# A decoder layer: bias columns on VectorE, sums in another order, and fewer adds from PSUM

### Which function is being tuned?

```python
x = x + attn(layernorm(x))      # softmax(q) @ (softmax(k).T @ v) @ Wo + bo, layernorm
# xattn, on f = layernorm(x):
h   = tanh(txt @ Ws + (f @ W)[:, :, None] + b)      # L x T x D for each batch
rho = h @ w + (1 - q_mask) * -1e30
a   = softmax(rho) @ txt
x   = x + tanh(a @ Wcw.T + bcw) * f + tanh(a @ Wcb.T + bcb)
# ffn, on g = layernorm(x); top-2 of g @ gate_w + gate_b, probs = softmax of the two
y_e = silu(((g @ w1 + b1) * (g @ w2 + b2)) @ wg + bg) @ w3 + b3
x   = x + sum over the two chosen experts of probs * y_e
```

### Which lines change?

Five things are changed. The copy of batch 1's transposed queries goes from ahead of all adds to group 2, and the preparation of the text mask goes behind the query maximum. The adds from PSUM are those of groups 11 to 13, not 11 to 15, which leaves eight of fourteen. For batch 1 the overflow bias columns are made by DVE from the columns it already has, with a one-hot of the owner on all partitions, three multiplies and a reduction, in place of the six matmuls and a copy; the transposes of `we` move ahead of the tile's last matmuls. The three partial sums of batch 1 have a semaphore each, and the first PSUM sum is added ahead of the second partial sum.

```diff
 def from_psum(g):
-    return GROUPS + 11 <= g < GROUPS + 16
+    return GROUPS + 11 <= g < GROUPS + 14
...
-attention_dve = {(6, 2): [5], ...}
+attention_dve = {(2, 0): ["qE"], (6, 2): [5], ...}
...
-chain_pe = [{0: [0], 5: [6], 6: [9], 8: [10]}, {5: [7], 8: [11]}, {8: [12]}]
+chain_pe = [{0: [0], 5: [6], 6: [9], 8: [11]}, {5: [7]}, {8: [12]}]
-chain_dve = [{..., 8: [10, 11], 9: [12]}, {..., 7: ["we", "owner"]}]
+chain_dve = [{..., 8: ["over_cols", 11], 9: [12]}, {..., 7: ["we", "owner"]}]
...
 # DVE, stage "owner" (last_tile, passed, owner_f now on P partitions, not E)
+if b == 0:
+    nc.vector.tensor_scalar(owns[:], owner_f[0:E, :], row_f[:], None, ALU.is_equal)
+else:
+    link(nc.vector.tensor_tensor(owns_all[:], expert_id[:].unsqueeze(1).broadcast_to([P, OVER, E]),
+                                 owner_f[:].unsqueeze(2).broadcast_to([P, OVER, E]), ALU.is_equal))
+if stage == "over_cols":
+    for r in range(3):
+        last = nc.vector.tensor_tensor(
+            over_parts[:, r], cols[:, r * E * FC:(r + 1) * E * FC].rearrange("p (e c) -> p c e", c=FC)
+            .unsqueeze(2).broadcast_to([P, FC, OVER, E]),
+            owns_all[:].unsqueeze(1).broadcast_to([P, FC, OVER, E]), ALU.mult)
+    link(last)
+    nc.vector.tensor_reduce(over_cols[:, b].rearrange("p r k -> p (r k)"),
+                            over_parts[:].rearrange("p r c k e -> p (r c k) e"), X, ALU.add)
...
 # DVE, add_last_sums
-dve.wait_ge(sums_in[b], 16 * (SUMS[b] - 1))
-for i in more:
-    link(nc.vector.tensor_tensor(rows_of, rows_of, sum_rows(b, i), ALU.add))
-for j in range(LAST):
-    dve.wait_ge(t["sum"], j + 1)
-    ...
-dve.wait_ge(last_sum_in, 16)
+dve.wait_ge(sum_in[first], 16)
+dve.wait_ge(t["sum"], 1)
+link(nc.vector.tensor_tensor(rows_of, rows_of, tile_sums[0], ALU.add))
+dve.wait_ge(sum_in[second], 16)
+link(nc.vector.tensor_tensor(rows_of, rows_of, sum_rows(b, second), ALU.add))
+dve.wait_ge(t["sum"], 2)
+link(nc.vector.tensor_tensor(rows_of, rows_of, tile_sums[1], ALU.add))
+dve.wait_ge(t["sum"], 3)
+link(nc.vector.tensor_tensor(rows_of, rows_of, tile_sums[2], ALU.add))
+dve.wait_ge(sum_in[late], 16)
...
-dve.wait_ge(mask_in, 16)        # ahead of stage 1 of batch 0's attention
-for b in range(B):
-    ...
 if stage == "q":
     ...
+    dve.wait_ge(mask_in, 16)
+    for b in range(B):
+        ...
...
     attention(1, "C")
-    attention(1, "qE")
```

More of the change, by code:

```diff
@@ L207, in decoder_layer_program @@
         beyond = sb("beyond", [P, C, E])
-        last_tile = sb("last_tile", [E, E])
-        passed = sb("passed", [E, OVER, E])
-        owner_f = sb("owner_f", [E, OVER])
+        last_tile = sb("last_tile", [P, E])
+        passed = sb("passed", [P, OVER, E])
+        owner_f = sb("owner_f", [P, OVER])
         owner = sb("owner", [1, B, OVER], I32)
-        owns = sb("owns", [E, B, OVER])
+        owns = sb("owns", [E, OVER])
+        owns_all = sb("owns_all", [P, OVER, E])
+        over_parts = sb("over_parts", [P, 3, FC, OVER, E])
         over_cols = sb("over_cols", [P, B, 3 * FC, OVER])
@@ L245, in decoder_layer_program @@
         combined = [[sem(f"combined{b}_{i}") for i in range(SUMS[b])] for b in range(B)]
-        sums_in = [sem(f"sums_in{b}") for b in range(B)]
-        last_sum_in = sem("last_sum_in")
+        sums_in = sem("sums_in")
+        sum_in = [sem(f"sum_in{i}") for i in range(SUMS[B - 1])]
         over_w_in = [[sem(f"over_w_in{b}_{k}") for k in range(OVER)] for b in range(B)]
@@ L306, in decoder_layer_program @@
         attention_pe = {0: [5], 11: [8], 13: [9]}
-        attention_dve = {(6, 2): [5], (9, 1): [6], (12, 1): [7], (14, 0): [8], (15, 1): ["h1T"], (18, 0): [9]}
+        attention_dve = {(2, 0): ["qE"], (6, 2): [5], (9, 1): [6], (12, 1): [7], (14, 0): [8], (15, 1): ["h1T"], (18, 0): [9]}
         N0 = GROUPS
@@ L328, in decoder_layer_program @@
         SPLIT = 3
-        chain_pe = [{0: [0], 5: [6], 6: [9], 8: [10]}, {5: [7], 8: [11]}, {8: [12]}]
+        chain_pe = [{0: [0], 5: [6], 6: [9], 8: [11]}, {5: [7]}, {8: [12]}]
         chain_act = [{1: [1], 6: [7]}, {}, {2: [3]}]
-        chain_dve = [{2: ["sums"], 3: [4], 5: [5], 6: [7, "used"], 8: [10, 11], 9: [12]},
+        chain_dve = [{2: ["sums"], 3: [4], 5: [5], 6: [7, "used"], 8: ["over_cols", 11], 9: [12]},
                      {0: ["max"], 1: [2], 3: ["stats"], 5: [6], 6: [8, 9, "slots"], 7: ["we", "owner"]}]
@@ L399, in copy_weights @@
             def copy_weights(b, k):
-                sp.wait_ge(v["owner"], 2 * (b + 1))
+                sp.wait_ge(v["owner"], 2 + b)
                 e = sp.value_load(owner[0:1, b, k:k + 1], min_val=0, max_val=E - 1)
@@ L408, in load_sums @@
                 for i in sums_in_turn(b):
-                    last = b + 1 == B and i == sums_in_turn(b)[-1]
                     sp.wait_ge(combined[b][i], 16 * len(range(i, SUMMED[b], SUMS[b])))
                     sp.dma_start(sum_rows(b, i), total[b][i][0:L].rearrange("(c p) d -> p c d", p=P))\
-                        .then_inc(last_sum_in if last else sums_in[b], 16)
+                        .then_inc(sum_in[i] if b + 1 == B else sums_in, 16)
             def store_rows(b):
@@ L812, in cross_end @@
                     pe.wait_ge(v["slot"], b + 1)
-                    pe.wait_ge(v["over_cols"], b + 1)
+                    if b == 0:
+                        pe.wait_ge(v["over_cols"], 1)
                     for c in range(C):
@@ L831, in over_bias @@
                     mm = nc.tensor.matmul(R[:, 2 * P + r * OVER:2 * P + (r + 1) * OVER],
-                                          bias_rows[:, r * P:(r + 1) * P], owns[:, b, :], start=True, stop=True)
+                                          bias_rows[:, r * P:(r + 1) * P], owns[:], start=True, stop=True)
                 mm.then_inc(t["over_cols"], 1)
@@ L961, in chain_steps @@
                 for stage in chain_pe[part].get(n, []):
[L962 to L965, removed]
+                    cross_end(1, stage)
             def tile_sum(n):
@@ L1227, in cross_end @@
                 if stage == "owner":
-                    link(nc.vector.tensor_tensor(last_tile[:], first_tile[0:E, :], tiles_e[0:E, :], ALU.add))
+                    link(nc.vector.tensor_tensor(last_tile[:], first_tile[:], tiles_e[:], ALU.add))
                     link(nc.vector.tensor_tensor(
-                        passed[:], last_tile[:].unsqueeze(1).broadcast_to([E, OVER, E]),
-                        tile_f[0:E, :].unsqueeze(2).broadcast_to([E, OVER, E]), ALU.is_le))
+                        passed[:], last_tile[:].unsqueeze(1).broadcast_to([P, OVER, E]),
+                        tile_f[:].unsqueeze(2).broadcast_to([P, OVER, E]), ALU.is_le))
                     link(nc.vector.tensor_reduce(owner_f[:], passed[:], X, ALU.add))
@@ L1234, in cross_end @@
                     nc.vector.tensor_copy(owner[:, b, :], owner_f[0:1, :]).then_inc(v["owner"], 1)
-                    nc.vector.tensor_scalar(owns[:, b, :], owner_f[:], row_f[:], None, ALU.is_equal)\
-                        .then_inc(v["owner"], 1)
+                    if b == 0:
+                        nc.vector.tensor_scalar(owns[:], owner_f[0:E, :], row_f[:], None, ALU.is_equal)\
+                            .then_inc(v["owner"], 1)
+                    else:
[9 more added lines that the diff above has]
+                    nc.vector.tensor_reduce(over_cols[:, b].rearrange("p r k -> p (r k)"),
+                                            over_parts[:].rearrange("p r c k e -> p (r c k) e"), X, ALU.add)\
+                        .then_inc(v["over_cols"], 1)
                 if stage == 11:
@@ L1262, in add_sums @@
             def add_sums(b):
-                dve.wait_ge(sums_in[b], 16 * SUMS[b])
+                dve.wait_ge(sums_in, 16 * SUMS[b])
                 for i in range(1, SUMS[b]):
@@ L1271, in add_last_sums @@
             def add_last_sums(b):
-                first, *more, late = sums_in_turn(b)
+                first, second, late = sums_in_turn(b)
                 rows_of = sum_rows(b, first)
-                dve.wait_ge(sums_in[b], 16 * (SUMS[b] - 1))
-                for i in more:
-                    link(nc.vector.tensor_tensor(rows_of, rows_of, sum_rows(b, i), ALU.add))
-                for j in range(LAST):
-                    dve.wait_ge(t["sum"], j + 1)
-                    tile_sum = sum_bank[j][:, :].rearrange("p (c d) -> p c d", c=C)
-                    link(nc.vector.tensor_tensor(rows_of, rows_of, tile_sum, ALU.add))
-                dve.wait_ge(last_sum_in, 16)
+                tile_sums = [sum_bank[j][:, :].rearrange("p (c d) -> p c d", c=C) for j in range(LAST)]
+                dve.wait_ge(sum_in[first], 16)
[8 more added lines that the diff above has]
+                dve.wait_ge(sum_in[late], 16)
                 for half in (slice(0, HALF), slice(HALF, C)):
@@ L1322, in _ @@
             full = (QT - 1) * Q4
-            dve.wait_ge(mask_in, 16)
-            for b in range(B):
[L1325 to L1330, removed]
```

(8 more changed lines are left out.)

### What does the profiler show before the change?

The page is one execution under the profiler, slowest core; times in us unless marked ns, Lnnn a source line. Parts: engine busy times, 40 slices in busy tenths (PEclk is TensorE's granted clock), DMA queues, the critical chain, the costliest instruction groups (busy, mean ns, idle before and its releaser), DMA issues.

```text
span 204.5 us, 3810 instructions
## 1 busy us (share of the span) xinstructions
PE 166.1 (81%) x1240; PEld 115.6 (57%) x1240; DVE 143.7 (70%) x507; ACT 140.0 (68%) x266; POOL 79.4 (39%) x86
## 2 busy tenths in 40 slices
PE   7778999575885474893886978998999999999990
PEld 7467773100210110520134568887999999999980
DVE  1778899999799999469996388877643333437515
ACT  2141469999999979996989567576365666665530
POOL 3386320202000002105720015856788672888810
PEclk9999999889699998569589999999999999999998
DMA  4497999930000000000116169932159999634563
GB/s 116 128 312 211 294 304 285 281 103 2 0 0 0 0 3 0 0 0 28 52 38 187 51 251 363 325 33 36 55 170 298 369 375 221 105 31 65 57 139 89
DMA packets 33121, 27.49 MB, mean 134 GB/s; under 512 B 2239, under 2 KB 31037, under 8 KB 33101
## 3 DMA queue, kind: packets, MB, share of 16 engines
q1 hardware_dynamic: 27677, 23.92, 37.2%
q0 software_dynamic: 4576, 2.93, 10.8%
q10 hardware_dynamic: 848, 0.39, 0.7%
HBM read 10.41 MB, written 7.65 MB: 88 GB/s over the span
## 4 chain that ended last, share of the span: by engine, by line
PE 42%; DVE 32%; ACT 15%; DMA 5%; issue 3%; POOL 1%; DVEq 0%; ACTq 0%
PE bank L870 11%; PE bank L860 11%; DVE ring L1115 11%; ACT ring L617 9%; PE bank L881 5%; PE bank L775 5%; PE bank L711 5%; DVE ring L1112 5%; ACT ring L609 3%; DMA total<-shared 2%; DVE stats L1009 2%; DMA shared<-in_x_dram 2%; DMA hrow<-total 1%; PE bank L797 1%; PE bank L821 1%
## 5 line engine op out<-in xcount | busy, mean ns | idle before, releaser
L775 PE MATMUL bank<-ring,w_pad 128*32 128x512 f32 x308 | 48.8, 708 | 19.5 <-ACT ring L617 19.4
L617 ACT ACTIVATE ring<-ring 128x1536 f32<-128x1536 f32 (+2 forms) x38 | 56.5, 1494 | 3.1 <-DVE ring L1112 1.8
L523 POOL DMA_INDIRECT total<-shared x27 | 42.6, 1576 | 20.0 <-ACT shared L672 10.0
L1115 DVE TENSOR_SCALAR ring<-FT,txtT 128x512 f32<-128x512 f32 x102 | 41.8, 478 | 0.0
L775 PEld LDWEIGHTS bank<-ring,w_pad 128*32 128x32 f32 x308 | 7.4, 116 | 49.8 <-ACT ring L617 45.4
L454 POOL TENSOR_TENSOR rstd<-var_eps,minus_half 128x4 f32<-128x4 f32 x7 | 7.5, 1078 | 59.1 <-DVE var_eps L1014 59.1
L609 ACT ACTIVATE ring<-FT,txtT 128x512 f32<-128x512 f32 x38 | 26.5, 709 | 0.0
L1313 DVE COPY hT<-bank 128x128 f32<-128x128 f32 x30 | 8.6, 287 | 24.8 <-PE bank L711 24.6
L511 POOL DMA_INDIRECT sent<-hrow,slot x16 | 15.6, 978 | 15.9 <-DVE slot L1226 11.6
L870 PE MATMUL bank<-shared,wall 128*128 128x128 f32 x128 | 17.2, 277 | 0.7 <-DVE shared L1304 0.7
L860 PE MATMUL bank<-hT,wall 128*128 128x128 f32 x128 | 17.0, 276 | 0.0
(11 more groups left out here) (204 smaller groups left out, 268.8 us busy)
## 6 DMA issues: line engine op xcount, KB each, us to landing
ring<-wall SPq DMA_DIRECT2D x14, 640.0 KB, 5.6
wall<-in_L_ffn_w_dram SPq DMA_DIRECT2D x24, 128.0 KB, 3.5
wall<-in_L_ffn_wg_dram SPq DMA_DIRECT2D x8, 256.0 KB, 3.9
sent<-pad_row SPq DMA_DIRECT2D x2, 975.0 KB, 7.9
total<-pad_row SPq DMA_DIRECT2D x5, 320.0 KB, 5.0
shared<-sent SPq DMA_DIRECT2D x2, 780.0 KB, 5.9
hrow<-total SPq DMA_DIRECT2D x4, 256.0 KB, 3.1
shared<-in_x_dram SPq DMA_DIRECT2D x2, 256.0 KB, 3.2
```

The lines of the kernel that those rows point to most:

```text
L523: nc.gpsimd.indirect_dma_start(out=total[b][side], out_offset=bass.IndirectOffsetOnAxis(ap=hs[:, b, i, TOK:TOK + 1].bitcast(U32), axis=0), ...
L617: last = nc.scalar.activation(ring[:, slot, 0:n - by_act, :], ring[:, slot, 0:n - by_act, :], ACT.Tanh)
L775: mm = nc.tensor.matmul(bank[7][q * QW:(q + 1) * QW, :], w_pad[:, QW - 1 - row:2 * QW - 1 - row], ring[:, slot, i, :], start=(row == 0), s ...
L1115: ins = nc.vector.tensor_scalar(ring[:, slot, i, :], FT[:, b, :], txtT[:, b * T + t0 + i:b * T + t0 + i + 1], None, ALU.add)
```

### How long did it take before?

| | |
|---|---|
| time, median of 3 (lowest, highest) | 205.79 us (205.67, 207.14) |
| profiled execution: its own time, span | 206.2 us, 204.5 us |
| busy: PE, DVE, ACT, POOL | 81%, 70%, 68%, 39% |
| chain that ended last: PE, DVE, ACT, DMA | 42%, 32%, 15%, 5% |
| adds from `FT` (L1115): number, mean, six in a row | 102, 478 ns, 2.45 us |
| adds from PSUM (L1112): fourteen in a row | 9.30 us |
| last row scatter of batch 0 (POOL L511) | 102.91 us, for 0.96 us |
| first long tanh (ACT L617) of the text groups | 31.09 us |
| sums of the tail: from PSUM (L1281, three) | 2.13 us |

### What happened to the run time?

Slower: a run takes 2.4% more time than it did.

The kernel got slower. The median of six runs is 210.16 us (207.86 to 213.89) against 205.73 us of the kernel before (204.20 to 207.14), a ratio of 1.0244 with a 95% interval of 1.0189 to 1.0298.

What follows compares the result with a forecast made beforehand. The prediction saw no single limit and priced each part where it acts: 0.6 + 0.6 + 1.2 + 0.5 = 2.9 us saved, giving 202.9 us as likeliest, with a range of 201.6 to 205.0 us.

Steps and rivals of the forecast that it cites:

- four gains: Start of batch 0's text groups 0.6 us, batch 0's end 0.6, batch 1's routing 1.2, tail 0.5: together 2.9 us.
- the six adds: Batch 0's end: 0.66 us each from PSUM, 0.41 from SBUF, 1.5 us of DVE time; 0.6 us passes on.
- strongest way to slower: Batch 0's end: adds from SBUF hold GpSimd's scatter 2.5 us, rows land at 111.2 us, kernel ends at about 206.3 us.
- The moved query copy: Start of batch 0's text groups: DVE's copy moved behind group 1 frees about 0.6 us, then ACT sets the pace.
- The moved mask work: Start of batch 0's text groups: frees next to nothing, since the query maximum waits for its matmuls anyway.
- The bias columns: Batch 1's routing: six matmuls, 1.50 us of PE, replaced by about 1.3 us of DVE operations; gain 1.2 us.
- PE follows PE to the end: Batch 1's routing: from the bias matmuls on, PE waits on PE until the end; 1.2 us of gain counted.
- The tail: End of kernel: a 0.71 us sum from PSUM moves ahead of the second partial sum's arrival; gain 0.5 us.
- the limit: Tail: the last partial sum, loaded about 198 us and some 3 us on the way, limits the gain to 0.5 us.

### Why was the prediction wrong?

The prediction was 202.9 us, a sum of four gains, with a chance of 5% for slower by over 1%. Measured were 210.16 us, 2.4% slower.

**The main cause: fewer adds from PSUM let DVE's adds from SBUF run into POOL's scatter and hold it.** With the one line that makes five PSUM groups three, and nothing else, the kernel took 211.74 us against 203.80 on the same chip, and even its fastest run took 208.23. The changed kernel with that line undone was level with the kernel before by the ratio (1.0032, 0.9987 to 1.0077), though its median over all runs stayed above (206.63 us). In the changed trace one scatter instruction takes 4.98 us instead of 0.96, beside ten fast adds in near succession; the rows land 4.6 us later, and PE waits 6.4 us for them. With the later of those adds read from a second PSUM copy, no scatter instruction took over 1.23 us, and two runs took 204.7 us, two 208.5. The Trainium skill, "SBUF — State Buffer", section "Who interferes with whom", says that VectorE in a two-port mode, which `tensor_scalar` can enter, and GpSimd lock a shared pair of ports against each other, and that transfers issued by GpSimd starve for their descriptors meanwhile. The traces agree in who holds whom (0.41 us an add and a held scatter from SBUF, 0.66 us and no hold from PSUM); the page has the lock last for one instruction, and here a scatter instruction was held across ten of them.

**The step that failed is the counting of the six adds as freed time.** The prediction priced 1.5 us of DVE time, for six adds moved from PSUM to SBUF, and let 0.6 us of it pass on. Nothing passed: PE's expert tiles hung on the scattered rows, which had been ready only 0.9 us before DVE's last adds let the first copy of them start, and these rows came 4.6 us later. The hold did appear, as the prediction's strongest way to slower, but sized as the six moved adds (2.5 us), which gave 206.3 us, less than 1% slower. That had the wrong adds: the six moved ones cost the scatter only 0.3 us. Those behind them, from SBUF before as well, came 1.6 us earlier and met the scatter, which had just ended when they ran before (it ended at 103.87 us, they began at 104.08).

**A cost that was not in the sum: PE's clock.** In the profiled run the stretch from the first copy of transposed expert rows to the end of batch 1's scores took 11.25 us instead of 7.53, at a granted clock of 0.66 in the window from 114 to 126 us instead of 1.00; it had fallen to 0.50 of full, the 1.2 GHz level, in PE's idle wait. With 50 transposes of the identity put into that wait the clock stayed at 1.00, the stretch took 7.55 us and the kernel 208.68 us; 28, which left 3 us idle, did not keep it in the profiled run. The profiled run is not alone in this: the mean granted clock was 0.906 to 0.931 in the six runs of the changed kernel, 0.940 to 0.958 in the four with 50 transposes. So 2.05% (1.0122 to 1.0287) stay with the late rows when the clock is kept, the rest of the change included. How much the clock adds to the 2.44% is not resolved, since these intervals overlap and the clock also fell in a run without the wait.

**The moved query copy: right, and given back.** Predicted were 0.6 us for taking DVE's copy from ahead of the first adds. With the mask work at its old place, the first long tanh came 0.54 us earlier than before. In the change it came 0.58 us later.

**The moved mask work: taken as next to nothing, and it cost about 1 us or more.** Behind the query maximum it meets POOL's addition of 128x512, and one or two operations of 0.22 us take up to 1.3 us. The first long tanh came at 30.55 us with neither of the two slowed, at 31.35 to 31.67 us in the three profiled runs with one and at 33.67 and 33.90 us in the two with both, where PE's steps in between took longer too. Undoing this move, with the five groups back, moved the ratio from 1.0032 to 0.9938 (each against the kernel before on its own chip), about 1%, though the intervals just overlap.

**The bias columns: right where they act, lost behind.** Predicted were 1.2 us of the 1.5 us of PE that the six small matmuls took, on the premise that PE follows PE to the end. PE's lag shrank by 1.5 us, from 7.6 to 6.07, so DVE's new work (1.14 us) cost nothing there. But the end did not follow PE. From the traces: POOL adds batch 1's tiles nearly back to back, one each 1.86 us, from when the start rows of batch 1 are stored. That store stands in SP's queue behind the load of batch 1's scattered rows, whose scatter stood ahead of the six matmuls already (it starts 7.6 us later, 147.76 instead of 140.17), and behind weight copies: it was issued 6.7 us later than before (170.81 instead of 164.13), and POOL's first add behind it came 8.6 us later (180.98 instead of 172.38). So nothing of the 1.5 us was left; why the store took longer to arrive (8.6 us is more than 6.7) stays open, and no run tests this alone.

**The tail: the saving came, the limit did not.** Predicted were 0.5 us, cut short by the last partial sum. From POOL's last addition to the end are 10.4 us instead of 11.2: 0.8 us. The last partial sum was no limit; the final additions (208.92 us) follow the sum ahead of them (208.19 us, for 0.69) without a wait.

The three gains outside the adds (0.6, 1.2 and 0.5 us) were to be 2.3 us, 1.1%. With the five groups and the mask put back, which leaves these three, the kernel gained 0.6% (0.9938, 0.9882 to 0.9994); none of them was run alone.

### What carries over to other kernels?

Where GpSimd issues transfers, look at what VectorE runs beside them: a slower operation that reads PSUM can be the faster choice, and time saved ahead can move other fast operations into the same place; the other way round, small work of VectorE can wait for nearly all of a long GpSimd instruction (0.22 us became 1.24 us beside one of 1.32 us). Before counting freed engine time as gain, ask what the next consumer waits for; here it was the transfer, whose rows came only 0.9 us before they were used.

### What was unexpected of the hardware?

The hold is not one add long. With the one line alone, the held scatter instruction ended 0.12 us after a run of six adds that DVE's own wait ended (3.02 us); in the changed kernel it went on through a 0.18 us copy from PSUM and four more adds where there was no such pause (4.98 us). An instruction beside the six adds ahead of these took only 1.24 us; it ended at 100.41 us, 0.28 us ahead of the end of that run. Why a given instruction meets the run early or late was not tried.

What fills PE's wait, and how far, decided the clock behind it: in one profiled run each, 3.3 us of transposes followed by 3.05 us of idleness ended at half clock, 5.7 us of them followed by 0.74 us at full clock.
